# Band attention: values three units behind the scores; one exponential placed later in a turn of full attention

**Trace summary.** The page is one execution under the profiler, slowest core; times in us unless marked ns, Lnnn a source line. Parts: engine busy times, 40 slices in busy tenths (PEclk is TensorE's granted clock), DMA queues, the critical chain, the costliest instruction groups (busy, mean ns, idle before and its releaser), DMA issues. The chain is left out here.

```text
span 615.7 us, 21646 instructions; the slowest of 8 cores (605.2 to 615.7 us)
## 1 busy us (share of the span) xinstructions
PE 500.2 (81%) x9242; PEld 310.7 (50%) x9242; DVE 408.1 (66%) x1606; ACT 288.9 (47%) x516; POOL 158.6 (26%) x238
## 2 busy tenths in 40 slices
PE   3799845899997999999998987888981367788597
PEld 2467502343455464554545544756640256676474
DVE  3675675899996999998677822554531658862751
ACT  1444102555575777677786673322350034545242
POOL 1343310122101321332224666323332000000243
PEclk9899957999998999999999998889986579989799
DMA  8369959973053000000000000000679844000001
GB/s 231 108 163 151 121 77 175 190 184 98 2 173 92 3 3 4 5 3 4 4 4 5 5 4 3 1 1 0 54 94 152 174 129 113 7 5 5 2 17 69
DMA packets 36386, 40.57 MB, mean 66 GB/s; under 512 B 11182, under 2 KB 30110, under 8 KB 36162
## 3 DMA queue, kind: packets, MB, share of 16 engines
q1 hardware_dynamic: 35138, 39.01, 32.1%
q0 software_dynamic: 1152, 0.17, 0.2%
HBM read 26.61 MB, written 9.12 MB: 58 GB/s over the span
## 5 line engine op out<-in xcount | busy, mean ns | idle before, releaser
L960 ACT ACTIVATE full_probs<-full_pS 128x464 f32<-128x464 f32 (+6 forms) x304 | 177.4, 628 | 112.5 <-PE full_pS L89 111.0
L974 DVE TENSOR_REDUCE full_maxes<-full_pM 116x1 f32<-116x444 f32 (+7 forms) x261 | 143.4, 589 | 19.4 <-PE full_pM L89 18.1
L89 PE MATMUL full_pM<-full_k_local,full_q_local 117*32 117x401 bf16 (+17 forms) x1408 | 116.3, 333 | 3.0 <-DVE full_maxes L983 1.1
L89 PE MATMUL full_pS<-full_q_local,full_k_local 120*32 120x232 bf16 (+5 forms) x1920 | 101.1, 282 | 7.4 <-ACT full_probs L960 6.8
L904 PE MATMUL full_pO<-full_probs,v_far 128*17 128x232 f32 (+6 forms) x1216 | 98.2, 396 | 0.3
L983 DVE CUSTOM_DVE_ANT_0 masked<-full_pM,mask_wide 116x380 bf16<-116x380 f32 (+9 forms) x160 | 82.9, 527 | 19.6 <-issue 18.0
L89 PEld LDWEIGHTS full_pS<-full_q_local,full_k_local 120*32 120x32 bf16 (+1 forms) x1920 | 45.7, 96 | 44.5 <-ACT full_probs L960 27.8
L89 PEld LDWEIGHTS full_pM<-full_k_local,full_q_local 117*32 117x32 bf16 (+1 forms) x1408 | 37.0, 94 | 47.0 <-DVE full_maxes L974 21.5
L1369 ACT ACTIVATE band_probs<-band_pS 128x1024 f32<-128x1024 f32 (+2 forms) x40 | 37.2, 941 | 34.6 <-PE band_pS L102 33.4
L1380 DVE CUSTOM_DVE_ANT_0 band_masked<-band_pM,mask_q 128x160 bf16<-128x160 f32 (+1 forms) x138 | 36.7, 314 | 19.6 <-issue 18.7
L1259 PE MATMUL band_pM<-band_k_op,band_q_op 96*32 96x160 bf16 (+1 forms) x513 | 24.7, 260 | 21.5 <-DMA band_k_op<-k_parts 19.3
(11 more groups left out here) (201 smaller groups left out, 863.1 us busy)
## 6 DMA issues: line engine op xcount, KB each, us to landing
band_q_op<-q_parts SPq DMA_DIRECT2D x18, 145.0 KB, 3.2
band_k_op<-k_parts SPq DMA_DIRECT2D x18, 145.0 KB, 3.2
full_k_local<-k_parts SPq DMA_DIRECT2D x12, 200.5 KB
full_k_local<-k_parts SPq DMA_DIRECT2D x6, 401.0 KB
proj_a_xt<-in_L_attn_a_x SPq DMA_DIRECT2D x4, 512.0 KB, 10.2
full_q_local<-q_parts SPq DMA_DIRECT2D x24, 72.5 KB
full_q_local<-q_parts SPq DMA_DIRECT2D x12, 145.0 KB
q_parts<-proj_b_parts SPq DMA_DIRECT2D x4, 348.0 KB, 8.9
```

The lines of the kernel that those rows point to most:

```text
L89: mm = pe.matmul(out[first:end], stationary[:, first:end], moving, start=start, stop=stop)
L960: act.activation(probs[0:rows, u % 2, 2 * pair:2 * pair + 2, unit.lo:unit.width], pS[0:rows, pair, :, unit.lo:unit.width], ACT.Exp).then_i ...
L974: dve.reduce_max(out, bank[0:QW, 0:p.width], AX.X).then_inc(ring_read, 1)
```

**Old kernel.**

- time, median of 3 runs: 615.05 us (611.23 to 620.28)
- profiled execution, its own time: 617.53 us
- span of its slowest core: 615.7 us (cores 605.2 to 615.7)
- busy PE, DVE, ACT, POOL: 500.2, 408.1, 288.9, 158.6 us
- granted TensorE clock, core 7: 0.924
- exponentials of full attention: 96.9 to 374.0 us
- exponentials of band attention: 500.6 to 571.8 us

**Reference program.**

```python
x = x + _L0_attn_a_ref(_layernorm(x), Wq, Wk, Wv, Wo)      # full, causal, distance bias
x = x + _L0_ffn_ref(_layernorm(x), ...)
x = x + _L0_attn_b_ref(_layernorm(x), Wq, bq, ...)         # |key - query| <= 64
x = x + _L0_ffn_ref(_layernorm(x), ...)
...
attn = softmax(q @ k.T + bias or mask);  out = attn @ v
```

**Patch.** Full attention: the exponential of the merge weights is issued after the second unit's exponentials of a local turn, and no longer ahead of the first unit's. Band attention: step `at` multiplies the values of query tile `at - 3`, no longer `at - 2`; the copies of finished values and the sums made from them move one step later too, and there is one step more. The maxima's steps stay, and so do the four buffers of exponentials.

```diff
             for u, unit in enumerate(UNITS):
                 rows = KEY_TILES[unit.tile][1]
-                if u in STARTS and unit.turn in LOCAL_TURNS:
-                    m = LOCAL_TURNS.index(unit.turn)
-
-                    act.wait_ge(beyond_done, m + 1)
-                    act.activation(weights[:, m], beyond[:], ACT.Exp).then_inc(weights_done, 1)
-
                 wait_past(act, p_used, u - 1)
...
                 if u - 1 in CHUNK_ENDS:
                     copy_sums(u - 1)
+                if u - 1 in STARTS and unit.turn in LOCAL_TURNS:
+                    m = LOCAL_TURNS.index(unit.turn)
+
+                    act.wait_ge(beyond_done, m + 1)
+                    act.activation(weights[:, m], beyond[:], ACT.Exp).then_inc(weights_done, 1)
...
+VALUES_AFTER = 3
...
-        steps = G * BT + 3
+        steps = G * BT + VALUES_AFTER + 1
...
-        turn_at = {g * BT + end + 3: [(g, v)] for g in range(G) for v, end in enumerate(BAND_ENDS)}
+        turn_at = {g * BT + end + VALUES_AFTER + 1: [(g, v)] for g in range(G) for v, end in enumerate(BAND_ENDS)}
...
-                if 2 <= at < G * BT + 2:
-                    values(*divmod(at - 2, BT))
+                if VALUES_AFTER <= at < G * BT + VALUES_AFTER:
+                    values(*divmod(at - VALUES_AFTER, BT))
...
-                if at >= 2:
-                    g, t = divmod(at - 2, BT)
+                if at >= VALUES_AFTER:
+                    g, t = divmod(at - VALUES_AFTER, BT)
                     if g < G and t in BAND_ENDS:
...
-                        dve.wait_ge(o_ready, at - 1)
+                        dve.wait_ge(o_ready, at - VALUES_AFTER + 1)
```

**Outcome.** The edit saved 0.73% of the run time.

Over 20 runs each, the changed kernel took 611.62 us (607.81 to 655.72) and the kernel before 616.75 us (611.23 to 636.75). The ratio is 0.9927, with a 95% interval of 0.9898 to 0.9957: about 4.5 us faster, between 2.6 and 6.3. It is a real gain, and a smaller one than forecast. The ratio leaves out a few runs in which some cores ran at a lower granted TensorE clock, 655.72 us among them.

What follows compares the result with a forecast made beforehand. TensorE and VectorE were taken to share the pace. Gains of 4.6 us in full attention, 3 and 2 in the band, less 0.5, made about 9 us; forecast 607 us, leaving a little for VectorE, range 600 to 614.

Steps and rivals of the forecast that it cites:

- Full attention, 4.6 us forecast for the wait for exponents that vanishes: Full attention: ScalarE's 7.7 us wait for merge-weight exponents vanishes; 0.4 us gained in four turns, 1 us in three.
- Band, 3 of the 8 us of waits for the exponential: Band: values wait 7.0 us at loading, 1.1 at multiplication for the newest exponential; 3 counted, as VectorE paces a part.
- a part back, with VectorE as the reason: Whole kernel: the sum is about 9 us, forecast 607, leaving a little for what VectorE takes back.
- Band, 2 us from maxima that are stored about 1 us earlier for three groups: Band: a copy and a normalisation leave the path ahead of the maxima's flip; first scores' 5.2 us wait falls about 2.
- The end, 0.5 us lost for one more tile of values: Band's end: one more tile of values behind the last scores costs some 0.5 us.
- The way to a slower kernel: Both stages: VectorE paces, freed waits become ring-bank waits, moved values tiles add 0.6 us four times: about 617.5 us.

**Why the prediction was wrong.**

The forecast was 607 us from 615.05, a gain of 8 us; measured were 4.5 us (611.62 against 616.75, ratio 0.9927, 0.9898 to 0.9957). The direction was right, and the time lay in the range of 600 to 614, but the size was almost twice too large. By the profiles the excess lies in the band: 4.5 us were forecast there (3 for exponentials, 2 for maxima, less 0.5 at the end), and 1.0 was measured.

**The main cause.** The gain that was made came from full attention, 277.3 to 272.0 us. The band fell only from 77.0 to 76.0 us, because there TensorE is held back by the supply of its own instructions, and because a part of the waits that were costed wasn't the exponential's (below). Instructions arrive by DMA in packets of 16,384 bytes, one for each block of 254 or 255 matmuls and weight loads, and after a pause TensorE went on 1.41 us behind the end of a packet (1.29 to 1.54), at the same places in the program on all 8 cores. The matmuls' waits for exponentials, copies and maxima fell from 11.6 to 5.9 us per core, and the pauses at block starts grew from 2.2 to 7.6. The time in which TensorE ran no matmul was 14.15 us before and 14.17 after. With 720 TensorE instructions taken out of the band (three of four mask strips left out, the narrow form kept), the pauses fell to 0.5 us and the same shift of the values was worth 3.2 us in place of 1.0, by an estimate at equal granted clock 1.8 in place of 0.4.

The Trainium skill, page "Runtime: NRT & Kernel Launch", section "Instruction fetch mechanics", says that an engine's instructions are fetched in 16 KiB blocks of 256 and that the cost of crossing a block is mostly hidden. The traces agree on the block. They differ on the cost: in this stage, where a block is through in under 4 us, the changed kernel paused for 7.6 us of 76.0 at block starts.

**Full attention, 4.6 us forecast for the wait for exponents that vanishes.** Right by the profiles. ScalarE's 7.7 us of waiting for the exponents of the merge weights went to nothing, TensorE's matmuls waited 5.3 us less for ScalarE, and the stretch fell by 5.3 us; over four profiled kernels with the old place and four with the new one the difference was 4.9. With this part alone the whole kernel took 613.93 us against 617.37 (ratio 0.9959, 0.9921 to 0.9997), a gain of 2.5 us that can't be told from 4.6.

**Band, 3 of the 8 us of waits for the exponential.** The step that failed, in two ways. First, the 8 us were not the price of the exponential. They add the loads' 7.0 us to the matmuls' 1.1, which lie in the same waits, and over all cores 5.0 of the loads' 6.8 us ended with VectorE's copy of finished values, up to 0.74 us after the exponential. The matmuls themselves were idle for the exponential for 0.9 us per core, and this went to nothing. Second, what the matmuls waited less, here and for copies and maxima, came back as pauses for instructions, 5.4 us of them. The prediction expected a part back, with VectorE as the reason, but matmuls waited for ring banks for only 0.2 us per core after the change. The signs stood in the trace before: pauses of TensorE's matmuls of up to 1.4 us with the releaser "issue", at places that are 254 or 255 instructions apart or a multiple of it, in a stage where a block took about 4 us.

**Band, 2 us from maxima that are stored about 1 us earlier for three groups.** This came true in part. TensorE's wait for them fell from 5.0 to 2.2 us, but the three groups together became only 1.2 us shorter: for the other 1.6, by this subtraction, TensorE merely got to its wait later. Counted from the first exponential of the group before, VectorE had the maxima split after 14.9, 14.2 and 13.7 us in the kernel before and after 13.1, 14.8 and 13.7 in the changed one: earlier once, later once, the same once. With the mask strips left out and the pauses gone the shift did bring them forward three times, by 0.7, 1.3 and 0.7 us. The two terms were also added as if they were independent, and all that the band gave, for both, was 1.0 us.

**The end, 0.5 us lost for one more tile of values.** Right: the last group took 17.4 us in place of 16.9.

**The way to a slower kernel**, waits turning into waits for ring banks, named the right kind of event, a wait that moves, but the wrong resource. In the band, instruction blocks took back most of the part; full attention gave more than its 4.6 us.

With the values' shift alone the kernel took 617.47 us against 617.37 (ratio 1.0008, 0.9972 to 1.0044), so this half of the change is worth nothing that can be measured here.

What stays open: how the band's missing 3.5 us divide between the misread waits, the supply of instructions and the chain of maxima and copies behind it; and why a packet is asked for only 1.4 us after the block before was begun, and whether it could be earlier. That wasn't tried.

**What to carry to other kernels.**

Before costing a wait that is to be removed, look at what the matmuls behind it wait for: here most of the loads' waits that were put down to the exponential ended with a copy. Then divide the stage's TensorE instructions, weight loads and matmuls together, by 254, and the stage's time by the number of blocks: here it came to about 4 us a block, and what was freed came back as pauses. In such a stage fewer instructions are worth a trial (720 fewer made the changed kernel's band 3.2 us shorter), but not bought by alternating wide and narrow matmuls, which made it over 20 us longer. Idle time with the releaser "issue" that recurs at a fixed distance in instructions is a resource of its own, and two gains in front of one limit are not added.

**What the runs showed of the hardware.**

- TensorE can run out of instructions with no contention in sight. In the pause at 522 us of the changed kernel the DMA engines moved nothing but the one packet of instructions, in about 1.1 us, and TensorE went on 1.4 us after it ended.
- A matmul of 128 columns of weights between groups of four matmuls of 32 is expensive: at a granted clock of 1.00 a head's mask and scores took 0.40 us in place of 0.15, although there were three matmuls fewer. The Trainium skill, page "TensorEngine Tiling (Array Packing)", section "Key Properties", says that a change of the tiling mode drains TensorE; the trace is in keeping with it, with 0.25 us more per head. The band went from 77.0 to 100.9 us, in part because the granted clock was 0.5 for longer in its first group. How much of it is the change of width, and how much the 256 columns streamed in place of 160, was not separated.
